# The forward transform of a long convolution as three products of rounded operands, on one core

## The edit

Each forward transform becomes three products of 97 rows: high transform by high data, low transform by high data, high transform by low data. ScalarE evicts x_proj as its high part into one of two buffers, and the new `low_project` on VectorE subtracts it from the PSUM bank for the low part. The next `project` and the `forward` now wait for the low part. The bias is on row 96 with blank rows 72 to 95 between, so GpSimd clears two buffers at the start; the bias and the transform matrix are cut into high and low by ScalarE and GpSimd. GpSimd makes the low part of the fourth piece of w1, which VectorE made before, and that of the sixth piece later than before. `residual(1)` and `merge(1)` come ahead of `spectrum(3)` and `forward(3)`. The host packs the arrays to suit.

```diff
--- before.py
+++ after.py
@@ -82,6 +82,8 @@
 W1P = HC * 128 // PIECES
 W2P = HC // PIECES
 WARM = 8
+BROW = 96
+XROWS = BROW + 1
 ROOTED = 3
 FIRST = (0, 3, KP)
 GE_RING, RING = 5, 6
@@ -136,7 +138,7 @@
         waug_s = pk65[:, at["waug"]]
         basis_s = pk65[:, at["basis"]].rearrange("p (a r) -> p a r", a=2)
         at = columns(ROWS108)
-        fwd_s = pk108[:PTOK + 1, at["fwd"]]
+        fwd_s = pk108[:XROWS, at["fwd"]]
         inv_s = pk108[:, at["inv"]].rearrange("p (a t) -> p a t", a=2)
         at = columns(LATE128)
         woa_s, wob_s = pkl[:, at["wo_a"]], pkl[:, at["wo_b"]]
@@ -172,7 +174,10 @@
         spec_s = sb("spec_s", [PF, 2, D])
 
 
-        xp_s = sb("xp_s", [PTOK + 1, PAIRS, D])
+        xp_h = sb("xp_h", [128, 2, 2, D], f32r)
+        xp_l = sb("xp_l", [128, 2, 2, D], f32r)
+        fwd_h = sb("fwd_h", [XROWS, PF], f32r)
+        fwd_l = sb("fwd_l", [XROWS, PF], f32r)
         p_s = [x_s[:PF, n * PAIRS * D:(n + 1) * PAIRS * D].rearrange("p (g d) -> p g d", d=D) for n in range(2)]
         zs_a = sb("zs_a", [DA, 2, HALF])
         zs_b = sb("zs_b", [128, 2, HALF])
@@ -182,6 +187,7 @@
         xs_a = sb("xs_a", [DA, TOK])
         xs_b = sb("xs_b", [DB, TOK])
         yt_a = y_a = sb("y_a", [DA, TOK])
+        bin_s = y_a[:, :D]
         yt_b = y_b = sb("y_b", [128, TOK])
 
         tokw_flat = tokw_s[:, :KP, :].rearrange("p a d -> p (a d)")
@@ -219,6 +225,8 @@
         ld_x = [sem(f"ld_x{t}") for t in range(NT)]
         tok_done, spec_mm, tr_done, px_done, fwd_done, gate_mm, wo_done = map(
             sem, ["tok_done", "spec_mm", "tr_done", "px_done", "fwd_done", "gate_mm", "wo_done"])
+        xp_blank, bias_hi, bias_lo, px_lo, fwd_hi, fwd_lo = map(
+            sem, ["xp_blank", "bias_hi", "bias_lo", "px_lo", "fwd_hi", "fwd_lo"])
         tr2_done, rt_done, gtr_done, up_done, gb_done, down_done, unit_done = map(
             sem, ["tr2_done", "rt_done", "gtr_done", "up_done", "gb_done", "down_done", "unit_done"])
         w1_first, win_hi, w1_hi, w2_hi, sm_hi, win_lo, sm_lo = map(
@@ -350,7 +358,6 @@
             load_x(3)
             sp.dma_start(win_s[:, :, :], win).then_inc(ld_win, 16)
             load_x(4)
-            sp.dma_start(xp_s[PTOK:PTOK + 1, :, :], binx).then_inc(ld_binx, 16)
             sp.dma_start(pk65[:, :], rows65).then_inc(ld_65, 16)
             sp.dma_start(pk108[:, :], rows108).then_inc(ld_108, 16)
             for q in range(2):
@@ -376,6 +383,8 @@
             g.memset(lg[:, :, :], 0.0).then_inc(lg_set, 1)
             g.memset(minus_half[:, :], -0.5)
             g.memset(euler[:, :], math.e).then_inc(powers_set, 1)
+            g.memset(xp_h[:].bitcast(f32), 0.0).then_inc(xp_blank, 1)
+            g.memset(xp_l[:].bitcast(f32), 0.0).then_inc(xp_blank, 1)
             g.memset(b2_hl[:, :].bitcast(f32), 0.0).then_inc(b2_blank, 1)
             g.memset(sel_r[:, :].bitcast(f32), 0.0).then_inc(sel_blank, 1)
             g.memset(gT[:, :].bitcast(f32), 0.0).then_inc(no_gates_set, 1)
@@ -445,11 +454,20 @@
 
             pool.wait_ge(sel_blank, 1)
             pool.dma_start(sel_r[:2 * E, :], c_sel).then_inc(ld_sel, 16)
+            pool.wait_ge(ld_binx, 16)
+            pool.wait_ge(xp_blank, 2)
+            pool.wait_ge(second_blank, 1)
+            pool.wait_ge(bias_hi, 1)
+            g.tensor_tensor(xp_l[BROW:XROWS].rearrange("p r q d -> p (r q) d"), bin_s[BROW:XROWS, None, :].broadcast_to([1, 4, D]),
+                            xp_h[BROW:XROWS].rearrange("p r q d -> p (r q) d").bitcast(f32), ALU.subtract).then_inc(bias_lo, 1)
+            pool.wait_ge(bias_lo, 1)
             pool.wait_ge(ld_w1[0], 16)
             pool.wait_ge(xn_ready[0], 6)
             g.tensor_copy(w1_h[:, :, :W1P], piece1(0)).then_inc(w1_first, 1)
             pool.wait_ge(powers_set, 1)
             inverse_deviation(0, 3)
+            pool.wait_ge(fwd_hi, 1)
+            g.tensor_tensor(fwd_l[:, :], fwd_s, fwd_h[:, :].bitcast(f32), ALU.subtract).then_inc(fwd_lo, 1)
             inverse_deviation(0, 4)
             pool.wait_ge(xn_ready[0], 2 * NT)
             low_w1(0)
@@ -459,14 +477,15 @@
             inverse_deviation(1, 0)
             inverse_deviation(1, 1)
             small_lows()
+            low_w1(3)
             low_w1(4)
-            low_w1(5)
             exponentials(0)
             low_w2(2)
             low_w2(3)
             inverse_deviation(1, 2)
             inverse_deviation(1, 3)
             inverse_deviation(1, 4)
+            low_w1(5)
             exponentials(1)
 
             def low(i):
@@ -491,6 +510,7 @@
             for k in range(len(FIRST) - 1):
                 c = slice(FIRST[k], FIRST[k + 1] + (FIRST[k + 1] == KP))
                 act.dma_start(tokw_s[:, c, :], tokw[:, c, :]).then_inc(ld_tokw[k], 16)
+            act.dma_start(bin_s[BROW:XROWS, :], binx).then_inc(ld_binx, 16)
             act.dma_start(pk128[:, :], rows128).then_inc(ld_128, 16)
 
             def cut_high(dst, src, done):
@@ -536,6 +556,9 @@
 
             act.wait_ge(eps_set, 1)
             load_table(ACT.Sqrt)
+            act.wait_ge(ld_binx, 16)
+            act.wait_ge(xp_blank, 1)
+            cut_high(xp_h[BROW:XROWS].rearrange("p r q d -> p (r q) d"), bin_s[BROW:XROWS, None, :].broadcast_to([1, 4, D]), bias_hi)
             deviation(0)
             deviation(1)
             act.wait_ge(ld_win, 16)
@@ -577,7 +600,9 @@
             def project(p):
 
                 act.wait_ge(px_done, p + 1)
-                nc.scalar.activation(xp_s[:PTOK, 2 * p:2 * p + 2, :], bank[4][:PTOK, :2 * D].rearrange("p (a d) -> p a d", a=2),
+                if p >= 2:
+                    act.wait_ge(fwd_done, p - 1)
+                nc.scalar.activation(xp_h[:PTOK, p % 2], bank[4][:PTOK, :2 * D].rearrange("p (a d) -> p a d", a=2),
                                      ACT.Copy).then_inc(px_ev, 1)
 
             def silu_a(h):
@@ -591,6 +616,8 @@
                                      bias=par_s[0:64, P_BZB:P_BZB + 1]).then_inc(silu_done, 1)
 
             filter_spectrum()
+            act.wait_ge(ld_108, 16)
+            cut_high(fwd_h[:, :], fwd_s, fwd_hi)
             project(0)
             cut_tile(0, 3, tr_done, 3)
             keep(3, 3)
@@ -735,6 +762,16 @@
                 v.tensor_tensor(win_h[64:128, 1, :], win_s[64:128, 1, :], win_h[64:128, 1, :].bitcast(f32),
                                 ALU.subtract).then_inc(win_lo, 1)
 
+            def low_project(p):
+
+                dve.wait_ge(px_ev, p + 1)
+                if p == 0:
+                    dve.wait_ge(xp_blank, 2)
+                if p >= 2:
+                    dve.wait_ge(fwd_done, p - 1)
+                v.tensor_tensor(xp_l[:PTOK, p % 2], bank[4][:PTOK, :2 * D].rearrange("p (a d) -> p a d", a=2),
+                                xp_h[:PTOK, p % 2].bitcast(f32), ALU.subtract).then_inc(px_lo, 1)
+
             def spectrum(p, parts=(0, 1)):
 
                 dve.wait_ge(fwd_done, p + 1)
@@ -930,9 +967,11 @@
             normalise(3)
             cut(0, 2)
             embed(4)
+            low_project(0)
             cut(0, 3)
             normalise(4)
             first_gate_b(0)
+            low_project(1)
             spectrum(0)
             first_gate_a(0)
             second_gate_a(0)
@@ -940,19 +979,20 @@
             spectrum(1)
             second_gate_b(0)
             low_w1(1)
+            low_project(2)
             mix(0, 0)
             add_short(0, 0)
             mix(0, 1)
             add_short(0, 1)
             spectrum(2)
             first_gate_b(1)
+            low_project(3)
             residual(0)
             stats(1, (0,), h2_s)
+            residual(1)
             spectrum(3)
-            residual(1)
             stats(1, (1,), h2_s)
             first_gate_a(1)
-            low_w1(3)
             cut(1, 0)
             cut(1, 1)
             second_gate_a(1)
@@ -1036,7 +1076,7 @@
                 if n == 0 and t >= 2:
                     pe.wait_ge(xt_ready, t - 1)
                 if n == 1 and t == 0:
-                    pe.wait_ge(px_ev, 4)
+                    pe.wait_ge(px_lo, 4)
                 if n == 1 and t == 1:
                     pe.wait_ge(h2_ready, 2)
                 if n == 1 and t == 3:
@@ -1053,7 +1093,7 @@
                 if p == 0:
                     pe.wait_ge(win_lo, 2)
                 else:
-                    pe.wait_ge(px_ev, p)
+                    pe.wait_ge(px_lo, p)
                 for q in range(2):
                     g = 2 * p + q
                     last = five(bank[4][:PTOK, q * D:(q + 1) * D], slice(g * PTOK, (g + 1) * PTOK), slice(0, D), 0,
@@ -1061,14 +1101,17 @@
                 last.then_inc(px_done, 1)
 
             def forward(p):
-                pe.wait_ge(px_ev, p + 1)
                 if p == 0:
-                    pe.wait_ge(ld_binx, 16)
-                    pe.wait_ge(ld_108, 16)
+                    pe.wait_ge(bias_lo, 1)
+                    pe.wait_ge(fwd_lo, 1)
                     pe.wait_ge(spec_ev, 1)
```

(14 more changed lines are left out.)

## The program it belongs to

```python
h = _L0_tok_ref(x, tok_W, tok_b)                       # patch embedding, 576 x 768 by 768 x 192
# _L0_attn_ref on layernorm(h):
x_short = depthwise_conv1d(x.transpose(0, 2, 1), w_short, 1).transpose(0, 2, 1) + b_short
proj = x @ w_in + b_in
x_proj, z_proj, v1, v2 = jnp.split(proj, 4, axis=-1)
z = jax.nn.silu(z_proj)
...
filt = (pos_basis @ w_filt + b_filt).T
conv = depthwise_conv1d(x_proj.transpose(0, 2, 1), filt[:, None, :], L // 2)[:, :, :L]
y = conv.transpose(0, 2, 1) * v1 * v2 * z
return (y + x_short) @ w_out + b_out
# then h += the above, and h += a feed-forward part of 8 experts on layernorm(h), weighted by the top 2 of 8
```

## Baseline

| | before |
|---|---|
| median of 3 runs | 104.98 us (104.88 to 105.14) |
| profiled execution, its own time | 104.99 us |
| its span | 103.2 us |
| TensorE busy | 97.6 us (95%), 722 matmuls |
| VectorE busy | 77.2 us (75%), 233 instructions |
| ScalarE busy | 60.4 us (59%), 142 instructions |
| GpSimd busy | 47.4 us (46%), 70 instructions |
| TensorE in 22 to 26 us, VectorE, ScalarE, GpSimd | 4.00, 3.87, 3.56, 2.94 of 4.00 us |
| TensorE in 34 to 38 us, VectorE, ScalarE, GpSimd | 4.00, 3.06, 3.19, 3.02 of 4.00 us |

### Its profile

One profiled execution on the slowest core, in us unless ns is written; L12 is line 12 of the kernel. 1 busy time (PEld: TensorE's weight loads), 2 busy tenths in 40 slices (PEclk: granted clock), 3 DMA queues, 4 the chain that ended last, 5 costly groups with the idle time before them and its releaser, 6 DMA issues. The chain is left out here.

```text
span 103.2 us, 2149 instructions
## 1 busy us (share of the span) xinstructions
PE 97.6 (95%) x722; PEld 88.6 (86%) x722; DVE 77.2 (75%) x233; ACT 60.4 (59%) x142; POOL 47.4 (46%) x70
## 2 busy tenths in 40 slices
PE   5999999999999999999999999999999998899970
PEld 2389987988988998879899999999998997899970
DVE  3008899769699949999997894996277649979990
ACT  1401497798988879927689943655544664264100
POOL 7400034277779699599373000595777460000000
PEclk9999999999999999999999999999999999999999
DMA  2999999990000000000000000000110000000003
GB/s 31 381 401 410 335 369 402 395 349 12 0 3 10 0 0 0 0 3 0 6 0 0 0 0 6 3 0 0 38 38 6 0 0 3 0 0 0 0 6 95
DMA packets 4275, 8.53 MB, mean 83 GB/s; under 512 B 506, under 2 KB 1959, under 8 KB 4264
## 3 DMA queue, kind: packets, MB, share of 16 engines
q1 hardware_dynamic: 3656, 7.49, 20.1%
q10 hardware_dynamic: 576, 0.88, 2.5%
q0 software_dynamic: 32, 0.02, 0.1%
HBM read 7.94 MB, written 0.44 MB: 81 GB/s over the span
## 5 line engine op out<-in xcount | busy, mean ns | idle before, releaser
L632 ACT ACTIVATE x_s<-bank,pk 128x256 f32<-128x256 f32 (+1 forms) x36 | 17.9, 496 | 20.4 <-PE bank L1004 20.1
L887 DVE SCALAR_TENSOR_TENSOR h_both<-bank,gt,h_both 128x192 f32<-128x192 f32 (+2 forms) x47 | 19.7, 453 | 4.7 <-PE bank L1219 2.0
L1004 PE MATMUL bank<-xth,w_h 128*128 128x256 f32 (+1 forms) x72 | 21.8, 309 | 0.1
L1004 PE MATMUL bank<-xtl,w_h 128*128 128x256 f32 (+1 forms) x72 | 20.1, 295 | 0.0
L646 ACT ACTIVATE gmhl<-x_s 128x256 fp32r<-128x256 f32 (+1 forms) x36 | 15.5, 436 | 0.4 <-DVE x_s L862 0.4
L1210 PE MATMUL bank<-w_hl,gmhl 128*128 128x192 f32 (+1 forms) x54 | 14.8, 274 | 0.1
L1211 PE MATMUL bank<-w_hl,gmhl 128*128 128x192 f32 (+1 forms) x54 | 14.8, 274 | 0.0
L1212 PE MATMUL bank<-w_hl,gmhl 128*128 128x192 f32 (+1 forms) x54 | 14.8, 273 | 0.0
L1004 PEld LDWEIGHTS bank<-xth,w_h 128*128 128x128 f32 x72 | 13.6, 188 | 1.0 <-ACT x_s L632 0.6
L873 DVE TENSOR_TENSOR gmhl<-x_s,gmhl 128x256 fp32r<-128x256 f32 (+1 forms) x34 | 11.8, 374 | 3.3 <-ACT gmhl L646 3.3
L1004 PEld LDWEIGHTS bank<-xtl,w_h 128*128 128x128 f32 x72 | 13.6, 188 | 0.0
(11 more groups left out here) (146 smaller groups left out, 232.1 us busy)
## 6 DMA issues: line engine op xcount, KB each, us to landing
stage<-w SPq DMA_DIRECT2D x6, 384.0 KB, 9.5
stage<-w SPq DMA_DIRECT2D x6, 288.0 KB, 12.3
x_s<-xt SPq DMA_DIRECT2D x3, 384.0 KB, 6.4
win_s<-win SPq DMA_DIRECT2D x1, 768.0 KB, 8.3
x_s<-xt SPq DMA_DIRECT2D x3, 192.0 KB, 4.8
tokw_s<-tokw ACTq DMA_DIRECT2D x1, 384.0 KB, 5.0
tokw_s<-tokw ACTq DMA_DIRECT2D x1, 288.0 KB, 4.0
out<-h_both SPq DMA_DIRECT2D x3, 96.0 KB, 1.7
```

The costliest lines, as they stand in the source:

```text
L632: nc.scalar.activation(ge[:, i % GE_RING, :w], bank[6 + i % 2][:, :w], ACT.Gelu, bias=par_s[:, P_B1 + j:P_B1 + j + 1]).then_inc(gelu_done, 1)
L887: return v.scalar_tensor_tensor(acc, src, gt[:n, t, e:e + 1], acc, ALU.mult, ALU.add)
L1004: last = mm(dst, a, b, start=start and k == 0, stop=stop and k == len(terms) - 1)
```

## Expected

TensorE was taken as busy throughout, with VectorE setting its pace in places. Of 0.8 us saved on transforms, most becomes a wait ahead of gate(1, 4) and 0.1 us is left: 104.8 us, range 104.2 to 105.4 us.

## Measured

Change in run time: -0.66%.

| | before | after |
|---|---|---|
| median of 20 runs | 104.89 us (104.67 to 105.46) | 104.16 us (103.82 to 105.39) |
| ratio after to before, 95% interval | | 0.9934 [0.9915, 0.9953] |
| profiled execution, its own time | 104.99 us | 104.00 us |
| its span | 103.2 us | 102.1 us |

What follows compares the result with a forecast made beforehand.

Steps and rivals of the forecast that it cites:

- the transforms: On TensorE, each of four forward transforms falls from about 0.73 to 0.53 us, saving 0.8 us in all.
- the forecast 0.1 us: At gate(1, 4) on TensorE: what is left of the 0.8 us saving after the wait ahead of it.
- where the rest goes: VectorE, some 0.4 us early, spends that on the fourth low part; most of 0.8 us becomes a wait before gate(1, 4).
- the w1 piece: Behind VectorE's gate at 35.21 us: removing the fourth piece, 1.1 us, only lengthens a wait for ScalarE; GpSimd has room.

## Afterwards

### Why the prediction was wrong

The main cause of the gain, 0.7% (104.89 to 104.16 us, ratio 0.9934 [0.9915, 0.9953]), is the move of the w1 pieces (low parts of the experts' first weights) between VectorE and GpSimd. It changes which engine goes first when the two meet near 41 us, VectorE with its last two additions ahead of the router, y_b and y_a, and GpSimd with a w1 piece, made in two halves. VectorE's first router instruction then starts 1.37 us sooner. The moves alone, with the old transforms, took 104.22 us against 105.01 us before on the same chip (ratio 0.9924 [0.9902, 0.9946]); the new transforms alone took 105.02 us (0.9993 [0.9962, 1.0023]).

- **Right in direction, too large: the transforms.** The prediction had each transform fall from 0.73 to 0.53 us on TensorE, four times 0.2 us, with only 0.1 us of that left at gate(1, 4), the last gate product of the stage. Measured, the first took 21.35 - 20.73 = 0.62 us, the second 23.26 - 22.69 = 0.57 us, the third 29.06 - 28.45 = 0.61 us and the fourth 32.90 - 32.31 = 0.59 us. By the prediction's way of reckoning the first three took 0.73, 0.70 and 0.73 us before, so each saved 0.11 to 0.13 us, little more than half of what was forecast. What the estimate left out is that the first of the three products holds the engine for 0.21 to 0.27 us, not 0.18 us. TensorE was 0.22 us early before the first transform (20.73 against 20.95 us), 0.50 us early at the inverse transform (25.48 against 25.98 us), and 0.31 us early at gate(1, 4) (35.62 against 35.93 us). The transforms' part is then 0.28 us at the inverse and 0.09 us at gate(1, 4). That this agrees with the forecast 0.1 us is partly luck, since both the saving and the wait were smaller than forecast. The 0.22 us at the start may belong to the moved load of the bias: all three profiles with the new transforms have it, but kernels that keep the old start differ among themselves too, by 0.1 us earlier and 0.2 us later at the first projection. Its cause was not tested.
- **Right in effect, wrong in place: where the rest goes.** VectorE was expected some 0.4 us early at the fourth low part and to spend that on it. It was 0.50 us early (the spectrum product at 30.02 against 30.52 us), and behind the low part 0.04 us early (the residual of tile 0 at 32.08 against 32.12 us). The wait that follows was expected ahead of gate(1, 4). TensorE waited earlier: 0.22 us ahead of the fourth transform, for its low part, and 0.32 us in loading the weights of the inverse transform behind it, for the last spectrum product.
- **Wrong, and the failed step: the w1 piece.** The prediction said that taking the fourth w1 piece from VectorE only lengthens a wait for ScalarE, and that GpSimd has room for it, so it put the move at nothing. With the moves alone the kernel took 0.79 us less (104.22 against 105.01 us). The first half is true on VectorE's own timeline: the wait grew from 0.78 to 1.78 us. What the prediction left out is that the two engines hold each other up. While VectorE made that piece (36.21 us, 0.56 us), a GpSimd subtraction of 128x8 took 0.56 us; without it, 0.20 us. So GpSimd came to its pieces 0.58 us sooner (37.26 against 37.84 us), 0.36 us of it from this, and that changed the meeting near 41 us. There VectorE's last addition ahead of the router, y_a of 128x288, took 1.26 us before and 0.44 us after, and the router's first addition started at 42.44 us before and 41.07 us after. The fourth piece was never moved without the sixth, so its own share of the 0.79 us is not known.
- **How that reaches the end.** The gate values follow from the router. Before, TensorE's weight loads near 49.8 us waited 0.28 us for them and 0.22 us for a high part on ScalarE, which itself had been held 0.23 us by a VectorE low part. After, these waits are gone. They are also gone with only the sixth w1 piece made later, and back (0.26 and 0.23 us) where one more small GpSimd subtraction restores the old meeting. The lead of TensorE over the kernel before grows from 0.31 us at gate(1, 4) to 0.79 us behind the gates' transposes and 0.94 us at 53 us. The stretch between gives 0.94 - 0.31 = 0.63 us of the 0.99 us by which the two profiled executions differ (104.99 and 104.00 us); the medians differ by 0.73 us.
- **Why the transforms alone bring nothing.** With the new transforms and the w1 pieces in their old places, gate(1, 4) is 0.27 us early, but TensorE then waits for the gate values at 49.69 us and comes out 0.14 us early; the time did not change beyond its interval. Whether they add anything once the w1 pieces are moved is open: the two kernels with moved pieces, ratios 0.9934 with the new transforms and 0.9924 with the old, cannot be told apart.

Two more kernels show that it is the meeting and not the load. With only GpSimd's sixth w1 piece made later, so that GpSimd was idle when VectorE added, VectorE had as much work as before, both additions took 0.44 us, and the kernel took 104.41 us (0.9957 [0.9924, 0.9990]). With the kernel after plus one GpSimd subtraction of 64x8, 0.20 us long, VectorE's addition took 1.26 us again and the kernel took 104.78 us (0.9985 [0.9966, 1.0005] of before). GpSimd was idle for 1.23 us right behind its pieces in that run, so 0.20 us more work on it had room; it cost 0.5% by its place in time (0.9985 against 0.9934; the two ratios were measured at different times, each against the kernel before).

The Trainium skill, page "SBUF — State Buffer", section "Who interferes with whom", says that a VectorE instruction with two SBUF inputs contends with a GpSimd instruction that reads SBUF, and that the later of the two to issue waits until the other is done. In the kernel before, the traces agree. The y_b addition started at 40.65 us, GpSimd's first half ended at 41.02 us, and the addition ended at 41.33 us, 0.31 us behind it; GpSimd's second half started at 41.10 us, y_a at 41.26 us, and y_a ended 0.31 us behind that half (42.52 against 42.21 us). In the kernel after, one meeting does not fit what the page says. GpSimd's second half started at 40.50 us and y_a only at 40.70 us, yet y_a took 0.44 us, as long as it takes with GpSimd idle, and it was GpSimd's half that ended late, at 42.03 us, 0.89 us behind the end of y_a. With the w1 pieces moved and the old transforms it was the same (40.63 and 40.93 us). So the order of the recorded starts does not always tell which engine goes first. Just ahead of these additions, VectorE's product that reads one operand from PSUM took 0.44 us at 39.98 us in the kernel after, although GpSimd's half ran from 39.41 to 40.42 us.

### What to carry to other kernels

Where VectorE and GpSimd both work on operands in SBUF, read their timelines side by side: an instruction that takes two or three times as long as its like (1.26 against 0.44 us here) may be held up by the other engine, and the profile counts that hold-up as busy time, not as idle time. Ask of each such meeting which of the two is on the critical path, and keep the other away from it: one GpSimd piece made at 54 us in place of 40 us gave 0.4% (104.41 against 105.01 us), with nothing made faster. A shift of 0.2 to 0.3 us on an engine with slack can then decide more than a saving on the busiest engine: 0.26 us of delay for GpSimd's pieces brought the 1.26 us addition back.

### What was not expected of the hardware

- An engine's turn seems to depend on how the meeting begins. In the three kernels in which the y_b addition began 0.37 to 0.49 us ahead of the end of GpSimd's first half (before 40.65 against 41.02 us, with the new transforms alone 40.38 against 40.87 us, after with the small subtraction 40.31 against 40.70 us), it was held up (0.68 to 0.80 us), and GpSimd's second half then went ahead of the y_a addition. In the two in which it began 0.08 us ahead of that end (after) or 0.01 us behind it (w1 pieces moved alone), it took 0.44 us, both additions went first, and GpSimd's second half took 1.53 and 1.60 us. These are five meetings, one profile each; what rule gives the turn was not settled.
- Small instructions can be long too, perhaps for the same reason. VectorE's product of 128x16 that makes the gate values takes 1.20 us before and 1.21 us after, while GpSimd subtracts two w2 pieces; additions of the same size on VectorE take 0.16 to 0.17 us elsewhere. No run took that meeting away, so neither the cause nor the cost is shown.
